# Probabilities times values by two wide matmuls per block of keys, with the column groups added on VectorE

### What does this kernel compute?

```python
scores = jnp.einsum('bhnd,bhmd->bhnm', q, k) / np.sqrt(hd).astype(np.float32)
scores = jnp.where(adjacency[None, None] > 0, scores, jnp.float32(-1000000000.0))
attn = jax.nn.softmax(scores, axis=-1)
o = jnp.einsum('bhnm,bhmd->bhnd', attn, v)
o = o.transpose(0, 2, 1, 3).reshape(B, N, D)
o = o @ Wo + bo
```

### What does the change do?

The three parts of the values now lie side by side for each head, so that one matmul takes all of them. The high part of the probabilities meets all three (99 columns), the low part the first two (66 columns), written to the second and third of the three column groups. A reduction on VectorE adds the three groups into an SBUF tile, from which `make_o` then works. TensorE's next `weigh_v`, and the output projection, wait for this reduction in place of the division. ScalarE and GpSimd write the parts of the values at their new places.

```diff
@@ -832,12 +832,13 @@
             q = [sb(f"q_{n}", [P, UW], F32R, ctx) for n in ("hi", "lo")]
             k_ = [sb(f"k_{n}", [P, UW], F32R, ctx) for n in ("hi", "lo")]
 
-            V3 = sb("V3", [P, 2, 3, UT, HEADS, HD + 1], BF16, ctx)
+            V3 = sb("V3", [P, 2, UT, HEADS, 3, HD + 1], BF16, ctx)
             zero = sb("zero", [P, HD], F32, ctx)
             vrest = sb("vrest", [P, UT, HEADS, HD], F32, ctx)
             negmax = sb("negmax", [P, 2, HEADS], F32, ctx)
             prob = sb("prob", [P, 2, HEADS, T], F32, ctx)
             probT = sb("probT", [P, 2, 2, 2 * HEADS, P], F16, ctx)
+            o_all = sb("o_all", [P, HEADS, HD + 1], F32, ctx)
             rden = sb("rden", [P, HEADS], F32, ctx)
             o_sb = sb("o_sb", [P, UT, D], F32, ctx)
             oT = sb("oT", [P, UW], F32, ctx)
@@ -1098,7 +1100,7 @@
                         nc.scalar.activation(k_[0][:], ps[:, 1, :], ACT.Copy).then_inc(k_hi.sem, 1)
                         act.wait_ge(v_mm.sem, v_mm.done(unit))
                         act.wait_ge(o_mm.sem, o_mm.done(unit - 2))
-                        nc.scalar.activation(V3[:, par, 0, :, :, 0:HD].rearrange("p a h c -> p (a h) c"),
+                        nc.scalar.activation(V3[:, par, :, :, 0, 0:HD].rearrange("p a h c -> p (a h) c"),
                                              ps[:, PS_G, :].rearrange("p (a c) -> p a c", c=HD),
                                              ACT.Copy).then_inc(v_1.sem, 1)
 
@@ -1245,11 +1247,13 @@
 
                     def make_o(unit, s):
                         dve.wait_ge(o_mm.sem, o_mm.done(unit, s + 1))
-                        acc = ps[:, PS_O, 0:HEADS * (HD + 1)].rearrange("p (h c) -> p h c", h=HEADS)
-                        nc.vector.reciprocal(rden[:].unsqueeze(2), acc[:, :, HD:HD + 1]).then_inc(rden_made.sem, 1)
+                        parts = ps[:, PS_O, 0:HEADS * 3 * (HD + 1)].rearrange("p (h n c) -> p h c n", h=HEADS, n=3)
+                        nc.vector.tensor_reduce(o_all[:], parts, AX.X, ALU.add).then_inc(o_sum.sem, 1)
+                        dve.wait_ge(o_sum.sem, o_sum.done(unit, s + 1))
+                        nc.vector.reciprocal(rden[:].unsqueeze(2), o_all[:, :, HD:HD + 1]).then_inc(rden_made.sem, 1)
                         dve.wait_ge(rden_made.sem, rden_made.done(unit, s + 1))
                         dve.wait_ge(oT_mm.sem, oT_mm.done(unit - 1))
-                        nc.vector.tensor_tensor(o_sb[:, s, :].rearrange("p (h c) -> p h c", h=HEADS), acc[:, :, 0:HD],
+                        nc.vector.tensor_tensor(o_sb[:, s, :].rearrange("p (h c) -> p h c", h=HEADS), o_all[:, :, 0:HD],
                                                 rden[:].unsqueeze(2).broadcast_to([P, HEADS, HD]),
                                                 ALU.mult).then_inc(o_out.sem, 1)
 
@@ -1424,7 +1428,7 @@
                             last.then_inc(pT_mm.sem, 1)
 
                     def weigh_v(unit, par, s):
-                        pe.wait_ge(o_out.sem, o_out.done(unit, s))
+                        pe.wait_ge(o_sum.sem, o_sum.done(unit, s))
                         if s == 0:
                             pe.wait_ge(v_3.sem, v_3.done(unit))
                         if s == 1:
@@ -1434,11 +1438,13 @@
                                 pe.wait_ge(pT_lo.sem, pT_lo.done(unit, 2 * s + j // 2 + 1))
                             h = head(j)
                             for k in range(2):
-                                for n, (a, c) in enumerate(((0, 0), (0, 1), (0, 2), (1, 0), (1, 1))):
-                                    last = nc.tensor.matmul(ps[:, PS_O, h * (HD + 1):(h + 1) * (HD + 1)],
-                                                            probT[:, s % 2, a, 2 * j + k, :],
-                                                            V3[:, par, c, s // 2 * 2 + k, h, :],
-                                                            start=k + n == 0, stop=(k, n) == (1, 4))
+                                v = V3[:, par, s // 2 * 2 + k, h, :, :].rearrange("p n c -> p (n c)")
+                                at = h * 3 * (HD + 1)
+                                nc.tensor.matmul(ps[:, PS_O, at:at + 3 * (HD + 1)], probT[:, s % 2, 0, 2 * j + k, :], v,
+                                                 start=k == 0, stop=False)
+                                last = nc.tensor.matmul(ps[:, PS_O, at + HD + 1:at + 3 * (HD + 1)],
+                                                        probT[:, s % 2, 1, 2 * j + k, :], v[:, 0:2 * (HD + 1)],
+                                                        start=False, stop=k == 1)
                         last.then_inc(o_mm.sem, 1)
 
                     def body(unit, par, back, more):
@@ -1458,7 +1464,7 @@
                         turn_p(unit, 1)
                         score(unit, 3, 0)
                         if back:
-                            pe.wait_ge(o_out.sem, o_out.done(unit, 1))
+                            pe.wait_ge(o_sum.sem, o_sum.done(unit, 1))
                             out_proj(unit - 1)
                         score(unit, 3, 1)
                         if back > 1:
```

More of the change, by code:

```diff
@@ L880, in build @@
             o_mm = count("o_mm", UT)
+            o_sum = count("o_sum", UT)
             rden_made = count("rden_made", UT)
@@ L956, in _ @@
                         for part in range(3):
-                            nc.gpsimd.memset(V3[:, par, part, :, :, HD:HD + 1], float(part == 0)).then_inc(v_ones, 1)
+                            nc.gpsimd.memset(V3[:, par, :, :, part, HD:HD + 1], float(part == 0)).then_inc(v_ones, 1)
                     pool.wait_ge(v_ones, 7)
@@ L985, in split_v @@
                     def split_v(unit, par):
-                        parts = [V3[:, par, n, :, :, 0:HD].rearrange("p a h c -> p (a h) c") for n in range(3)]
+                        parts = [V3[:, par, :, :, n, 0:HD].rearrange("p a h c -> p (a h) c") for n in range(3)]
                         rest = vrest[:].rearrange("p a h c -> p (a h) c")
@@ L1187, in _ @@
                 def _(dve):
-                    for c in (t1_out, *ln_stats, x1_made, q_lo, k_lo, v_rest, max_made, pT_lo, rden_made, o_out,
+                    for c in (t1_out, *ln_stats, x1_made, q_lo, k_lo, v_rest, max_made, pT_lo, o_sum, rden_made, o_out,
                               y2_out, y3_out, st3, res_made):
@@ L1228, in qkv @@
                                                 ps[:, PS_G, :].rearrange("p (a c) -> p a c", c=HD),
-                                                V3[:, par, 0, :, :, 0:HD].rearrange("p a h c -> p (a h) c"),
+                                                V3[:, par, :, :, 0, 0:HD].rearrange("p a h c -> p (a h) c"),
                                                 ALU.subtract).then_inc(v_rest.sem, 1)
```

### What did one profiled run look like?

One profiled execution on the slowest core, in us unless ns is written; L12 is line 12 of the kernel. 1 busy time (PEld: TensorE's weight loads), 2 busy tenths in 40 slices (PEclk: granted clock), 3 DMA queues, 4 the chain that ended last, 5 costly groups with the idle time before them and its releaser, 6 DMA issues.

```text
span 935.8 us, 20310 instructions
## 1 busy us (share of the span) xinstructions
PE 820.8 (88%) x7056; PEld 655.8 (70%) x7056; DVE 680.8 (73%) x1556; ACT 616.9 (66%) x1270; POOL 336.3 (36%) x358
## 2 busy tenths in 40 slices
PE   2659997899999999967469999999999999997993
PEld 1548885667788877755337777777777777776662
DVE  3548995987777776757536777777777777774996
ACT  1568876976565666523246777777777777775674
POOL 0232210000000000038133555566666666653876
PEclk9989997999999999989779999999999999997997
DMA  8000000000000000000000000000000000000012
GB/s 332 20 0 1 0 0 1 1 0 1 1 1 0 1 1 1 1 0 0 1 1 2 2 2 2 0 0 0 0 0 0 0 0 0 1 2 1 35 67 79
DMA packets 5806, 13.00 MB, mean 14 GB/s; under 512 B 896, under 2 KB 2048, under 8 KB 5504
## 3 DMA queue, kind: packets, MB, share of 16 engines
q1 hardware_dynamic: 5760, 12.41, 3.6%
HBM read 8.21 MB, written 4.19 MB: 13 GB/s over the span
## 4 chain that ended last, share of the span: by engine, by line
PE 13%; POOL 12%; issue 10%; DVE 8%; ACT 7%; POOLq 0%; DVEq 0%; ACTq 0%
PE ps L1438 2%; PE ps L1356 2%; PE ps L1377 2%; ACT prob L1109 2%; POOL rs L967 2%; POOL z L976 2%; PE ps L1411 2%; POOL X L1003 2%; POOL x L978 2%; POOL V L990 2%; ACT probT L1118 2%; ACT z L1090 1%; POOL V L992 1%; DVE bn L1320 1%; DVE y L1316 1%
## 5 line engine op out<-in xcount | busy, mean ns | idle before, releaser
L620 PE MATMUL ps<-Hhi,WX 128*128 128x512 f32 (+2 forms) x460 | 153.1, 399 | 9.2 <-ACT go_l L662 4.7
L733 POOL TENSOR_TENSOR h_sum<-Hhi,Hlo 128x512 f32 x16 | 31.0, 1945 | 284.8 <-PEq L76 281.0
L1109 ACT ACTIVATE prob<-ps,negmax 128x256 f32<-128x256 f32 x256 | 100.6, 488 | 25.0 <-DVE negmax L1235 24.9
L620 PEld LDWEIGHTS ps<-Hhi,WX 128*128 128x128 f32 x460 | 87.7, 191 | 34.2 <-ACT go_l L662 10.9
L1243 DVE TENSOR_TENSOR probT<-ps,probT 128x512 f16<-128x512 f32 x128 | 82.5, 686 | 36.3 <-ACT probT L1118 36.2
L1235 DVE TENSOR_REDUCE negmax<-ps 128x4 f32<-128x1024 f32 x64 | 78.1, 1220 | 24.1 <-PE ps L1411 23.3
L620 PE MATMUL ps<-Hlo,WX 128*128 128x512 f32 (+2 forms) x230 | 90.9, 395 | 0.0
L662 ACT ACTIVATE gi_l<-ps,bias 128x512 f32<-128x512 f32 (+2 forms) x66 | 44.5, 674 | 57.5 <-PE ps L620 55.8
L1438 PEld LDWEIGHTS ps<-V,probT 128*128 128x128 f16 x2560 | 71.1, 96 | 13.6 <-issue 8.6
L1438 PE MATMUL ps<-V,probT 128*128 128x33 bf16 x2560 | 76.2, 178 | 4.7 <-DVE probT L1243 3.7
L620 PE MATMUL ps<-hhi_l,WH 128*128 128x512 f32 (+2 forms) x256 | 73.6, 389 | 3.0 <-DVE hhi_l L709 3.0
(11 more groups left out here) (191 smaller groups left out, 2151.5 us busy)
## 6 DMA issues: line engine op xcount, KB each, us to landing
X<-in_x SPq DMA_DIRECT2D x8, 512.0 KB, 8.9
out<-res SPq DMA_DIRECT2D x16, 256.0 KB, 2.0
W_raw<-in_Wih SPq DMA_DIRECT2D x1, 1024.0 KB, 12.3
W_raw<-in_Whh SPq DMA_DIRECT2D x1, 1024.0 KB, 12.5
rows<-in_rows SPq DMA_DIRECT2D x1, 576.0 KB, 14.9
adj_sb<-in_adj SPq DMA_DIRECT2D x1, 256.0 KB, 2.7
adjT<-in_adjT SPq DMA_DIRECT2D x1, 256.0 KB, 2.9
W<-in_W SPq DMA_DIRECT2D x2, 128.0 KB, 9.0
```

What stands on the lines that cost most here:

```text
L620: return nc.tensor.matmul(ps[:, 4 * L + g, 0:N], W[:, w, p - 1, g * P:(g + 1) * P], v, start=start, stop=stop)
L1109: last = nc.scalar.activation(prob[:, s % 2, h, :], scores(s)[:, h, :], ACT.Exp, bias=negmax[:, s % 2, h:h + 1])
```

### How fast was the old version?

| | |
|---|---|
| time, median of 3 | 937.49 us (937.44 to 938.73) |
| profiled execution, own time | 937.56 us |
| its span, and mean granted TensorE clock | 935.8 us, 0.959 |
| TensorE busy | 820.8 us (88%) |
| VectorE busy | 680.8 us (73%) |
| ScalarE busy | 616.9 us (66%) |
| GpSimd busy | 336.3 us (36%) |
| matmuls of `weigh_v` (L1438) | 2560, 76.2 us busy, 4.7 us idle before them |
| their weight loads | 2560, 71.1 us busy |
| reciprocal (L1249), division (L1252) on VectorE | 173 ns and 291 ns each |

### What was predicted before the run?

TensorE was taken to bound the attention stage: of 1.9 us saved per unit about half survives VectorE's added reduction, 17 us in all, so 937.5 - 17 = 920.5 us, range 907 to 932.

### Did it help?

New time over old: 1.0103, so slower.

The change made the kernel slower: 948.23 us (median of 4, 945.1 to 948.64) against 937.75 us before. The ratio is 1.0103, with a 95% interval of 1.008 to 1.0126. The profiled execution took 948.08 us for a span of 946.2 us.

The account below looks back on a forecast made before the run.

Parts of the forecast that it names:

- TensorE sets the pace: Attention stage: TensorE, busy 49.40 of 50 us, is the limit; four shorter calls save 1.9 us per 23.2 us unit, 30 us in all.
- The reduction costs 0.5 to 0.6 us: VectorE, ahead of the reciprocal: reducing 396 elements per partition takes 0.5 to 0.6 us with hand-over, +2.2 us per unit.
- beyond one wait of TensorE its delay is mostly absorbed: TensorE waits about 1 us for the later split; elsewhere VectorE's idle 1.55 and 0.58 us absorb most of the delay.
- The forecast's own way to be slower: Strided reduction over 1.1 us, VectorE above 22 us per unit, late hand-overs stall other engines: about 945 us; slower given 0.09.
- VectorE's load before, put at 17.8 us per unit: VectorE's work per unit rises from 17.8 to about 20.0 us and still fits a unit that could shrink to 21.3.
- One call falls from 1.03 to 0.55 us: TensorE's weighing call: 40 matmuls become 16 over 1,320 columns, 0.55 us at 2.4 GHz, removing 0.47 us per call.
- The clock stays full: TensorE in the attention stage: call time was reckoned at the granted 2.4 GHz, with no term for a clock fall.

### Why was the prediction wrong?

**TensorE sets the pace (failed, the main step).** It was read from TensorE being busy 49.40 of 50 us. TensorE was indeed nearly full: before the change, over 13 output projections in a row (519 to 807 us), its matmuls waited for another engine only 3.5 us in all, at most 0.4 us at a time.

```profile
PE ps L1377 <- ACT oT L1068: 3.5, 13, 0.4
```

What a busy share cannot show is that chains through other engines were almost as long as TensorE's own work, so that they set the pace as soon as TensorE had less to do. With the wide matmuls and no reduction at all the unit shrank from 23.22 to 22.83 us, 0.39 us, not the 1.7 us that four calls save. In the stretch of 8.26 us that ends with the output projection nothing was gained, as it is set by a chain on other engines: row maximum, division and moments on VectorE, three small operations on GpSimd, normalisation and eviction on ScalarE. A wait of 0.32 us ahead of the projection stood in the trace before. In the other 14.96 us, 0.39 of the 0.84 us came through.

**The reduction costs 0.5 to 0.6 us (held), and beyond one wait of TensorE its delay is mostly absorbed (failed).** The reduction takes 0.56 us, 0.59 us to the next operation. The copy of it for tile 3, which stands ahead of the moments and of the split of tile 0, lies in that chain, so it added its whole length: the stretch went from 8.26 to 8.86 us with wide matmuls and to 8.87 us with narrow ones. The forecast saw the split as the late hand-over, with a wait of about 1 us there (0.75 us, and 0.3 us more in the middle of the call), but not the second hand-over, from the moments by GpSimd and ScalarE to the projection, which waits 0.5 us after it. That other copies are absorbed held for tile 0: leaving out its reduction alone changed nothing (947.7 us). Leaving out that of tile 3 alone brought 936.05 us, back to the time before (936.19 us on that chip). The forecast's own way to be slower was a reduction of over 1.1 us; at 0.56 us that is not what happened. VectorE's load before, put at 17.8 us per unit, was 18.02 us, and 20.6 us after; as a total it still fits the unit, and it did not decide the outcome.

**One call falls from 1.03 to 0.55 us (nearly held).** It fell to 0.61 us. The Trainium skill, on the page "TensorE: Matmul & The Clock Gate", section "Wait — 56ns, not 53.3ns?", has a floor of about 25 ns from start to start for small matmuls, and a fixed 2.5 ns beside the columns at the full clock. This trace agrees with both: 1.03 us over 40 matmuls is 26 ns each, and 1,320 columns with 16 times 2.5 ns, as an estimate from that page, are 0.59 us.

**The clock stays full (assumed without a term for it, failed).** After the change the granted clock fell to 0.50, its 1.2 GHz level, for about 3 us in every second unit, right behind TensorE's wait for the split; such a unit takes 24.4 us in place of 23.5. Filling the two waits with unused matmuls removed every fall in the loop. In the loop they were absent too with narrow matmuls and the reduction, and with wide matmuls without the reduction of tile 3; the wait for the split is shorter there, at most 0.6 and 0.4 us. The page "TensorE: Matmul & The Clock Gate" of the Trainium skill, section "What's actually happening", describes a gate that sets TensorE's clock by its recent activity. This case agrees: the falls came with the waits, of which the longest ahead of the fall was 0.82 us, and went when these were filled.

**The sum.** The main cause of the slowdown is the reduction in VectorE's chain: with the reduction added and the matmuls left narrow, 13 of the 16 units took 309.7 us in place of 301.7, with no clock fall. Over the same 13 units the kernel with the whole change lost 9.0 us, to rounding 13 x 0.33 = 4.3 us at full clock, which is the reduction's 0.6 less 0.27 by the wide matmuls, and 6 x 0.8 = 4.8 us by the clock (six of the 13 units had a fall). After them it lost 2.1 us, and ahead of them it gained 0.75 us; together this is the 10.4 us between the spans. With narrow matmuls, the reduction kept, the kernel took 947.55 us, about the same as the change: what the wide matmuls save, the clock takes back. Not tested is which hand-over closes the loop of a whole unit. With the eviction moved ahead of the normalisation on ScalarE, the projection no longer waited, but the unit stayed at 23.53 us. In that trace as in the one after the change the next unit's scores start about 0.25 us behind VectorE's split of the keys, 18.1 us into the unit, which points to that split.

### What carries over to other kernels?

Before work is moved from a full engine to one with idle time, follow the chain of hand-overs of one period from one work group to the next: if it passes through the engine that gets the work, the part of that work that stands in the chain is added in full, however idle that engine is on average (here 0.6 us per unit, with VectorE busy 18 of 23.2 us). Where the same operation stands in the order (the copy for tile 3 or that for tile 0) made a difference of 12 us (947.7 against 936.05 us). A busy share of 99% on an engine does not prove that taking work from it shortens the loop, as another chain can be almost as long; leaving out the added work, and adding it without the saving, shows both terms apart. Work taken from TensorE that only turns into waits can also cost the clock.

### What did the runs show of the hardware that was not expected?

The granted clock fell in strict alternation, one unit of 23.5 us at 1.00 and one of 24.4 us at 0.93, with the same instructions and nearly the same waits (0.75 and 0.82 us) in both. Waits of that size alone do not decide it.

The division on VectorE, which now reads two SBUF tiles and not PSUM, took 291 ns in 47 of its 64 calls, as before, but about 780 ns in 16 and 933 ns in one; its mean rose from 291 to 423 ns. One such call lies beside GpSimd's split of the values (first VectorE's line, then GpSimd's):

```profile
601.86 0.78 DVE L1256 TENSOR_TENSOR o_sb<-o_all,rden 128x128 f32<-128x128 f32 x1
```

```profile
601.21 1.27 POOL L992 TENSOR_TENSOR V<-vrest,zero 128x512 bf16<-128x512 f32 x1 [0.46 <-DVE vrest L1229]
```

It ends at 602.64 us, just after GpSimd's operation (602.48 us). The Trainium skill, page "SBUF — State Buffer", section "Who interferes with whom", says that a VectorE instruction with two SBUF inputs contends with a GpSimd instruction that reads SBUF, and that the order of issue decides which one blocks; these rows agree. With the division reading PSUM again, in the run without any reduction, all 64 calls took 290 to 293 ns. What it delayed seems to have had slack: the next row maximum still waited 0.72 us for TensorE.
